# In the second chunk of each token tile, the scan of the fourth channel block is issued behind the evictions of the second group pair

## What was changed

`scan(r, 3)`, with whatever it waits for, is issued after `add_parts(q, 1)` of the same chunk instead of before it. It still stands ahead of `add_parts(q, 2)`. The same instructions are run, on the same engine. This touches steps 0 to 11.

```diff
                     if with_p and i == 1 + s0 and not late:
                         scan(r, 2)
-                        scan(r, 3)
                     if with_a and i == g0 + 1:
                         gated(m, 1, j)
...
                     add_parts(q, 1)
+                    if with_p and i == 1 + s0 and not late:
+                        scan(r, 3)
                     if with_p and i in ((6, 7) if late else (4, 5)):
                         stats_p(r, 2 * i - (12 if late else 8))
```

## The program it belongs to

```python
x = L0_attn_u                                  # (4, 2048, 512) float32
sa, ca, ga, sb, cb, gb = modulation(L0_c, L0_wmod)
h = layernorm(x) * (1 + ca) + sa
# first half: gated linear recurrence along the tokens, per channel
u_g = h * sigmoid(einsum('btd,ed->bte', h, gate_w) + gate_b)
G = cumprod(tanh(a)); s = G * cumsum(b * u_g / G)      # s[t] = tanh(a)*s[t-1] + b*u_g[t]
x = x + ga * (c * s + d_eff * u_g)             # d_eff = d + low-rank term of mean(u_g)
# second half: feed-forward with 4-bit weights, 512 -> 2*1408 -> 512
h = layernorm(x) * (1 + cb) + sb
gate, up = split(einsum('bsh,oh->bso', h, w_gu))
y = einsum('bsi,hi->bsh', silu(gate) * up, w_down)
x = x + gb * y / sqrt(mean(y*y) + 1e-6)
```

## The kernel as it stood

| | |
|---|---|
| median of three runs | 1587.68 us |
| the profiled execution's own time | 1590.0 us |
| its span in the profile | 1588.2 us |
| TensorE matmul busy (PE) | 1481.6 us, 93% |
| VectorE busy (DVE) | 1271.4 us, 80% |
| ScalarE busy (ACT) | 852.6 us, 54% |
| GpSimd busy (POOL) | 744.9 us, 47% |
| mean granted TensorE clock | 0.974 |

### One profiled run, no edit

The page is one execution under the profiler, slowest core; times in us unless marked ns, Lnnn a source line. Parts: engine busy times, 40 slices in busy tenths (PEclk is TensorE's granted clock), DMA queues, the critical chain, the costliest instruction groups (busy, mean ns, idle before and its releaser), DMA issues.

```text
span 1588.2 us, 22103 instructions
## 1 busy us (share of the span) xinstructions
PE 1481.6 (93%) x6738; PEld 1170.0 (74%) x6738; DVE 1271.4 (80%) x2017; ACT 852.6 (54%) x1416; POOL 744.9 (47%) x791
## 2 busy tenths in 40 slices
PE   3886799999999999999999999999999999999997
PEld 2554578888877788888877888888877776777775
DVE  6558777979798897979788897979787887979674
ACT  2662646474655656474655656474655445454542
POOL 3022234546444354546444454546444554545354
PEclk7996899999999999999999999999999999999999
DMA  6353131304022231304122231304122122211110
GB/s 152 129 157 106 60 106 54 126 21 141 33 91 95 67 120 52 134 21 137 37 88 99 67 120 53 134 21 138 35 90 71 60 73 60 74 60 66 41 54 27
DMA packets 79263, 129.87 MB, mean 82 GB/s; under 512 B 15772, under 2 KB 17692, under 8 KB 79144
## 3 DMA queue, kind: packets, MB, share of 16 engines
q1 hardware_dynamic: 79144, 128.45, 24.8%
HBM read 78.08 MB, written 50.34 MB: 81 GB/s over the span
## 4 chain that ended last, share of the span: by engine, by line
PE 74%; DVE 11%; issue 8%; ACT 4%; POOL 2%; DMA 1%; SPq 0%; DVEq 0%; POOLq 0%; ACTq 0%
PE y_ps L1316 8%; PE y_ps L1318 8%; PE y_ps L1317 8%; PE bank L1251 6%; PE gate_ps L1303 6%; PE bank L1303 6%; PE up_ps L1303 6%; PE bank L1304 5%; PE gate_ps L1304 5%; PE up_ps L1304 5%; PE bank L1256 3%; DVE gate_sum L999 2%; DVE up_sum L999 2%; PE bank L1274 2%; PE bank L1282 2%
## 5 line engine op out<-in xcount | busy, mean ns | idle before, releaser
L542 POOL TENSOR_TENSOR up_sum<-up_sum,gate_sum 128x512 f32<-128x512 f32 x176 | 286.8, 1629 | 350.5 <-ACT gate_sum L695 350.5
L549 POOL TENSOR_TENSOR h<-up_sum,h 128x512 fp32r<-128x512 f32 x176 | 229.4, 1303 | 144.8 <-ACT h L701 144.8
L1316 PE MATMUL y_ps<-dn_w,h 128*128 128x512 f32 x704 | 276.9, 393 | 3.2 <-POOL h L549 1.2
L1318 PE MATMUL y_ps<-dn_w,h 128*128 128x512 f32 x704 | 276.4, 393 | 0.0
L1317 PE MATMUL y_ps<-dn_w,h 128*128 128x512 f32 x704 | 276.3, 393 | 0.0
L695 ACT ACTIVATE gate_sum<-gate_sum 128x512 f32<-128x512 f32 x176 | 110.8, 630 | 293.9 <-DVE gate_sum L999 292.8
L1303 PE MATMUL bank<-ffn_x,gu_w 128*128 128x512 f32 x469 | 192.1, 410 | 7.0 <-DVE gate_sum L999 6.4
L1303 PE MATMUL gate_ps<-ffn_x,gu_w 128*128 128x512 f32 x470 | 193.0, 411 | 5.8 <-DVE gate_sum L999 4.8
L1303 PE MATMUL up_ps<-ffn_x,gu_w 128*128 128x512 f32 x469 | 192.2, 410 | 5.7 <-DVE gate_sum L999 5.1
L701 ACT ACTIVATE h<-up_sum 128x512 fp32r<-128x512 f32 x176 | 111.2, 632 | 157.5 <-POOL up_sum L542 157.2
L999 DVE SCALAR_TENSOR_TENSOR gate_sum<-up_ps,gu_scale,gate_sum 128x512 f32<-128x512 f32 x176 | 131.3, 746 | 69.4 <-PE up_ps L1304 69.3
(11 more groups left out here) (141 smaller groups left out, 2789.2 us busy)
## 6 DMA issues: line engine op xcount, KB each, us to landing
rows<-in_L_attn_u_dram SPq DMA_DIRECT2D x64, 256.0 KB, 4.1
ug_scratch<-ugo SPq DMA_DIRECT2D x64, 256.0 KB, 2.4
chan_p<-ug_scratch SPq DMA_DIRECT2D x64, 256.0 KB, 3.0
xb<-in_L_attn_u_dram SPq DMA_DIRECT2D x64, 256.0 KB, 3.6
xnew_scratch<-xb SPq DMA_DIRECT2D x64, 256.0 KB, 2.0
xb<-xnew_scratch SPq DMA_DIRECT2D x32, 256.0 KB, 4.7
fin<-xnew_scratch SPq DMA_DIRECT2D x32, 256.0 KB, 5.2
out_dram<-xb SPq DMA_DIRECT2D x32, 256.0 KB, 2.0
```

The lines of the kernel that those rows point to most:

```text
L542: nc.gpsimd.tensor_tensor(Tu[:, q % 2, :], Tu[:, q % 2, :], Tg[:, q % 2, :], ALU.mult).then_inc(S_["h_ok"], 1)
L549: nc.gpsimd.tensor_tensor(H2[:, q % 2, :], Tu[:, q % 2, :], H1[:, q % 2, :].bitcast(F32), ALU.subtract).then_inc(S_["h2_ok"], 1)
L1316: nc.tensor.matmul(yps[s][:, :], H1[:, q % 2, rows_], V1[:, i, :], start=(i == 0), stop=False)
L1318: nc.tensor.matmul(yps[s][:, :], H2[:, q % 2, rows_], V1[:, i, :], start=False, stop=(i == NCH - 1)).then_inc(S_["d_mm"], 1)
```

## Forecast, written ahead of the run

TensorE was taken to set the pace, losing time only at bank waits. Removing 3 x 0.5 us and a few tenths gives about 2 us, counted as 1.2 us: 1587.7 - 1.2 = 1586.5 us, range 1582.5 to 1591 us.

## On the chip

Change in run time: -0.25%.

| | before | after |
|---|---|---|
| median of 20 runs each | 1590.2 us | 1585.53 us |
| ratio after to before, with its 95% interval | | 0.9975 [0.9967, 0.9983] |
| the profiled execution's own time | 1590.0 us | 1583.87 us |
| its span | 1588.2 us | 1582.1 us |
| TensorE matmul busy | 1481.6 us | 1477.1 us |

The kernel is faster by 4.0 us (0.0025 x 1590.2; interval 2.7 to 5.2 us).

The account below looks back on a forecast made before the run.

Parts of the forecast that it names:

- within 0.2%: Whole kernel: time within 0.2% of before, chance 0.62; faster by over 0.2% had 0.22, slower by over 0.2% had 0.16.
- What bounds the kernel there: Around the change TensorE sets the pace, almost without gaps; VectorE's order costs time only where TensorE waits for a bank.
- the price of the wait: Steps 3, 7 and 11: bank wait 0.58 us in step 7, eviction roughly 0.5 us earlier, 3 x 0.5 us removed.
- The discount: Later chunks: some of the about 2 us removed may be lost again, so 1.2 us is counted.
- The few tenths elsewhere: Outside steps 3, 7 and 11: a few tenths of a us removed; step 4 had lost about 0.1 us.
- Two readings behind the forecast: In step 4 the first scan is stretched beside a GpSimd multiply; in step 7 scans start a new sequence, run longer.
- What the scan delays in its new place: Pair 2, two output multiplies and pair 3 are delayed; pair 3 starts 0 to 0.4 us later, inside the slack.
- The strongest way to slower: Moved scan stretches about 1 us beside GpSimd's rms operation; TensorE waits some 0.4 us in each of 12 steps: 1592 us.

## Looking back

### Why the gain was three times the forecast

The forecast was 1.2 us less, with "within 0.2%" as the likeliest case at 0.62; measured were 4.0 us less (2.7 to 5.2), 0.25%. The direction was right, and the range of 1582.5 to 1591 us held the time, 1585.53 us. The size was not right. The likeliest case was missed narrowly, as the interval of the gain, 0.17% to 0.33%, reaches into it. That the forecast time of 1586.5 us came within 1 us of the measured one is partly luck: it starts from 1587.7 us, the median of three runs, and twenty runs of the same kernel gave 1590.2 us.

**The main cause.** Each step of the kernel computes the feed-forward of one token tile in chunks; in a chunk TensorE fills PSUM banks in four pairs, and VectorE evicts pairs 1 to 3. In the second chunk of steps 3, 7 and 11 TensorE waited for a bank that VectorE had not yet evicted, because VectorE had two scans and one more operation to do before pair 1. With the fourth block's scan behind that eviction the wait is gone. The chunk takes 11.79 us instead of 12.66 us in these three steps (11.89 us once), 2.6 us less together. The same chunk of the eight other steps from 1 to 10 lost 0.3 us together in smaller waits, and these are gone too. With the scan moved in steps 3, 7 and 11 alone the kernel took 0.9966 of the time before. With it moved in the nine other steps alone it took 0.9988, and the three waits stood as before. With a third scan put in front of pair 1 each wait was 1.0 us longer and the kernel 2.9 us slower.

**What bounds the kernel there** was read rightly: TensorE's stream has hardly a gap in the chunk, and VectorE's order costs only where a bank is late.

**The step that failed: the price of the wait.** The waits were put at 3 x 0.5 us from the 0.58 us that the profile prints. The cost of one in step 7 is 0.84 us by the starts of the matmuls: 0.96 us between two starts where a stream has 0.23, and 0.34 us to the next one, where it is again 0.23. The start of one matmul and the end of the one before overlap, so the printed idle time is less than the delay. All of it was gained, not 0.5 of 0.58: VectorE came to pair 1's first eviction 1.3 us earlier, counted from the start of the scan in front.

**The discount failed too.** Of the 2 us the forecast let 0.8 us be lost again in later chunks. Nothing was: once the wait was gone, no later chunk of these steps was longer for it in the two profiles of the changed kernel.

**The few tenths elsewhere** were there: 0.3 us over eight steps, 0.12 us of it in step 4, where the forecast had 0.1 us. None of it is printed as idle time; it shows in the starts of the matmuls alone.

**Two readings behind the forecast were off.** The forecast took the first of the two scans in step 4 as the stretched one. The first took 1.27 us, and the second, the one to be moved, 2.25 us, so VectorE's stretch ahead of pair 1 shrank from 5.01 us to 2.9 us and not by 1.3 us. The eviction of pair 1 still began only about 0.6 us sooner after its matmuls (0.04 us behind them in place of 0.63 us), close to the forecast 0.5 us, as VectorE then had to wait for them. And it said that the scans run longer where a sequence starts. In step 7 the longer part is the multiply that makes the first element of the sequence (128x1): ahead of the fourth block's scan it took 1.18 us, running into a GpSimd multiply, against 0.15 us ahead of the third's. The fourth block's scan itself took 1.28 us.

**What the scan delays in its new place** came out as forecast, 0 to 0.4 us. In step 4 pair 3 began without its 0.60 us of idle time, 0.07 us after its matmuls were done (0.04 us before the change); in steps 3, 7 and 11 it was 0.26 us. TensorE did not wait for it.

**The strongest way to slower did not happen**, and it went the other way round. It was that the moved scan would be stretched beside GpSimd's small rms operation. The moved scan does meet one, but the scan starts first and is not stretched: it takes 1.28 us (817.58 to 818.86 in step 7), and 1.27 or 1.28 us in all of steps 0 to 11. It is GpSimd's operation that ends with it:

```profile
817.96 0.89 POOL L523 TENSOR_TENSOR rms<-ssq,consts 128x2 f32<-128x2 f32 x1 [2.43 <-ACT rows L709]
```

against 0.20 us for the same operation in the kernel before. The Trainium skill, "SBUF — State Buffer", section "SBUF: two separate sides", says that VectorE with two inputs in SBUF and GpSimd take turns at a shared port pair, whoever starts first holding it for its whole instruction. The trace agrees here. It agrees too in step 4 of the kernel before, where GpSimd's multiply, recorded 0.23 us after the first scan's start, took 2.14 us, and the second scan behind it 2.25 us. Where the recorded starts are 0.04 us apart they do not tell who was first: the scan at 812.04 took 2.41 us beside GpSimd's multiply at 812.08, which took 1.29 us.

**What stays open.** The traces account for 2.9 us; the two measurements of the full change say 4.0 us (2.7 to 5.2) and 3.8 us (2.2 to 5.4). So 2.9 us fits both, and what is missing, about 1 us, is not clear of noise. Of the kernels with a part of the change, the one with the three steps alone took 5.4 us less (3.5 to 7.3, five runs) against 2.6 us in its trace, which noise alone does not cover. The one with the other nine took 1.9 us less (0.6 to 3.3) against 0.3 us, and the one with both scans left ahead of pair 1 and the `gated` multiply moved behind it instead 3.5 us less (2.1 to 4.9) against 2.1 us. Both profiles of the unchanged program have one more wait of 0.98 us in the first step and none of the six others has it, though that step as a whole is only 0.3 us or less shorter in five of these six (2.1 us in the first profile of the changed kernel, which has a low-clock stretch less there); why a program that differs only from step 3 on should have another first step is not known. The low-clock stretches (1.4 to 1.6 us each) and the losses at a step's start (0.7 to 0.8 us each) vary from one execution to the next, and eight profiles are too few to say whether the change shifts how often they come.

### What to carry to other kernels

Where the matmul engine runs without gaps and turns over few PSUM banks, look for the chunks where an evicting engine has other work in front of an eviction, and put behind it whatever is not needed yet; it does not matter which operation goes, only how long the stretch is. Price a bank wait by the distance between matmul starts, less the usual spacing, and add the slow restart; here the printed idle time gave two thirds of it, and nothing of the waits of 0.12 us and less. Before a difference of two spans is explained, take out what also differs between two profiles of one program: here that was more than half of 6.1 us.

### What the runs showed of the hardware

**A stretch at the lower clock can follow two short waits, and does not always.** In the kernel before, step 7, TensorE had just waited 1.07 us for a bank and 1.65 us for the scanned tile. Then the starts of seven matmuls in a row lay 0.43 us apart instead of 0.23 us, and the granted clock from 843.9 to 847.1 us was 0.50:

```profile
843.49 0.82 PE L1274 MATMUL bank<-ident,chan_p 128*128 128x128 f32 x4 [1.65 <-DVE chan_p L949]
843.96 0.78 PE L1303 MATMUL bank<-ffn_x,gu_w 128*128 128x512 f32 x1
844.54 0.63 PE L1304 MATMUL bank<-ffn_x,gu_w 128*128 128x512 f32 x1
844.97 0.63 PE L1303 MATMUL gate_ps<-ffn_x,gu_w 128*128 128x512 f32 x1
845.39 0.63 PE L1304 MATMUL gate_ps<-ffn_x,gu_w 128*128 128x512 f32 x1
...
847.10 0.45 PE L1303 MATMUL up_ps<-ffn_x,gu_w 128*128 128x512 f32 x1
```

That is the lower of the two levels, 1.2 GHz. The kernel after has the same two waits there (1.05 and 1.66 us) and kept the full clock. By the formula for the isolated gap in the Trainium skill, "TensorE: Matmul & The Clock Gate", section "Back-to-back issue gap", an estimate for 512 columns is 0.43 us at the lower level and 0.22 us at the higher; the trace has 0.43 and 0.23. The same section gives about 0.13 us for a sustained stream of 512 columns; the streams of this trace have 0.23 us, and the measurement decides.

**Who gets to run first, VectorE or GpSimd, is worth 0.8 us.** At the start of step 4 of the kernel before, GpSimd's multiply ran after the first of three VectorE subtractions; the three took 2.98 us and the next two, beside GpSimd's next multiply, 2.38 us:

```profile
537.13 2.98 DVE L986 TENSOR_TENSOR h_lo<-chan_a,h_hi 128x512 fp32r<-128x512 f32 x3
537.35 1.61 POOL L542 TENSOR_TENSOR up_sum<-up_sum,gate_sum 128x512 f32<-128x512 f32 x1 [3.93 <-ACT gate_sum L695]
540.04 2.38 DVE L978 TENSOR_TENSOR ffn_x<-chan_p,ffn_x 128x512 fp32r<-128x512 f32 x2
540.53 1.34 POOL L549 TENSOR_TENSOR h<-up_sum,h 128x512 fp32r<-128x512 f32 x1 [1.56 <-ACT h L701]
```

In the kernel after the same five ran one behind the other in 0.68 us each, and GpSimd's multiply beside them took 4.02 us:

```profile
536.75 1.88 DVE L986 TENSOR_TENSOR h_lo<-chan_a,h_hi 128x512 fp32r<-128x512 f32 x3
536.97 4.02 POOL L542 TENSOR_TENSOR up_sum<-up_sum,gate_sum 128x512 f32<-128x512 f32 x1 [3.93 <-ACT gate_sum L695]
538.55 1.28 DVE L978 TENSOR_TENSOR ffn_x<-chan_p,ffn_x 128x512 fp32r<-128x512 f32 x2
```

The first order cost TensorE a printed wait of 0.32 us, and in all 0.67 us in chunk 0 and 0.12 us in chunk 1. The loss came once in the profile of before and three times in that of the same program run again, so it differs between executions of one program.
